# Products of zeros in the array's waits of the first three passes, and two start-up loads that swap queues

## What was changed

The load of batch 0 is written out: its tokens and its 192 context columns stay on SP's queue, its 64 repeated context columns go to ScalarE's queue, second behind the vectors. The broadcast rows, which were second on ScalarE's queue, go to SP's queue behind the mask. A helper, keep_warm(n), issues n products of a 128x128 block of maskb[0] with 256 columns of it, which are zeros, into o_bank, where nothing reads them. It is called at nine places: 5 products once maskb is cleared and the vectors are in, 5 once the moments of batch 0 are done, 4 after the first transposes, 4 and 5 in the second pass, 2, 3, 3 and 1 in the third.

```diff
-            load(0)
+            sp.dma_start(x_all[:, 0:TT, :], x_t[:, 0:TT, :]).then_inc(batch_in[0], 16)
+            sp.dma_start(c_in[0][:, :, 0:DC], c_t[:, 0:TT, :]).then_inc(batch_in[0], 16)
             sp.dma_start(wlat_raw, ...)
             sp.dma_start(wctx_raw, ...)
             load(1)
             sp.dma_start(mask_all[:, :], ...)
+            sp.dma_start(row_b[:, :, :], rows.rearrange("(o r) d -> o r d", o=1).broadcast_to([P, 4, D])
+                         ).then_inc(rows_in, 16)
             sp.dma_start(wo_raw, ...)
...
+            def keep_warm(n):
+
+                for _ in range(n):
+                    pe.matmul(o_bank[:, 0:N], maskb[0][:, 0:P], maskb[0][:, 0:N], start=True, stop=True)
+
             def first_pass():
                 lat_transposes(0)
                 ctx_transposes(0)
+                keep_warm(4)
             def second_pass():
                 pe.wait_ge(wlat_lo_s, 1)
...
                 ctx_transposes(1)
+                keep_warm(4)
                 lat_transposes(1)
+                keep_warm(5)
                 q_transposes(0)
             def third_pass():
+                keep_warm(2)
                 k_transposes(0, 0)
...
                 scores(0, 6)
+                keep_warm(3)
                 q_transposes(1)
+                keep_warm(3)
                 prob_transposes(0, 0)
+                keep_warm(1)
                 lat_transposes(2)
                 prob_transposes(0, 2)
...
+            pe.wait_ge(setup_p, 2)
             pe.wait_ge(vecs_in, 16)
+            keep_warm(5)
+            pe.wait_ge(mv_ready, 1)
+            keep_warm(5)
             first_pass()
...
             act.dma_start(vecs_sb[:, :], vecs).then_inc(vecs_in, 16)
-            act.dma_start(row_b[:, :, :], rows.rearrange("(o r) d -> o r d", o=1).broadcast_to([P, 4, D])
-                          ).then_inc(rows_in, 16)
+            act.dma_start(c_in[0][:, :, DC:DC + DH], c_t[:, 0:TT, P:DC]).then_inc(batch_in[0], 16)
```

## The program it belongs to

```python
def xattn(x, latents, mask, ...):          # x: context (16, 256, 192); latents: (16, 256, 256)
    xn, ln = layernorm(x), layernorm(latents)
    q = ln @ Wq.T
    k, v = split(concat([xn @ Wkv.T, ln @ Wlkv.T], axis=1))
    qn, kn = rmsnorm(q, qn_g) * SCALE, rmsnorm(k, kn_g)      # per head, 4 heads of 64
    attn = softmax(where(full_mask, qn @ kn.T, -max))
    return (attn @ v) @ Wo.T + bo

def ffn(x, ...):
    light_out = feed_forward(x, light...)                    # hidden 128
    scores = coor_descent(x @ routing_token, k, 50 iterations, eps=1)
    top 256 of the tokens -> feed_forward(., heavy...)       # hidden 1024
    return light_out + heavy_out

x = x + xattn(ctx_768, layernorm(x), mask, ...)
x = x + ffn(layernorm(x), ...)
```

## The kernel as it stood

| what | value |
|---|---|
| time, median of 3 runs | 613.49 us (613.18 to 613.5) |
| profiled execution | 613.23 us, span 611.4 us |
| PE busy | 575.6 us (94%) |
| DVE busy | 489.2 us (80%) |
| ACT busy | 383.0 us (63%) |
| POOL busy | 341.1 us (56%) |
| chain that ended last | PE 70%; POOL 13%; DVE 10%; ACT 3%; issue 2%; DMA 1% |
| first row broadcast (row_b), issue to landing | 512 KB, 6.1 us |

### Profiler output for the unedited kernel

The page is one execution under the profiler, slowest core; times in us unless marked ns, Lnnn a source line. Parts: engine busy times, 40 slices in busy tenths (PEclk is TensorE's granted clock), DMA queues, the critical chain, the costliest instruction groups (busy, mean ns, idle before and its releaser), DMA issues.

```text
span 611.4 us, 11325 instructions
## 1 busy us (share of the span) xinstructions
PE 575.6 (94%) x3828; PEld 462.7 (76%) x3828; DVE 489.2 (80%) x1301; ACT 383.0 (63%) x804; POOL 341.1 (56%) x373
## 2 busy tenths in 40 slices
PE   1798999999999999999999998899999999999996
PEld 1566667767777777767777775689899898999986
DVE  3668899999999999999999978578988756556354
ACT  2568878778777777777677675555454445445452
POOL 1659899989989988888888976240100101011000
PEclk9989999999999999999999999999999999999999
DMA  8500101101100100110100000000000031010011
GB/s 296 172 6 31 35 2 35 36 2 35 35 8 29 35 23 14 35 34 2 35 2 2 1 2 2 0 1 2 1 0 1 2 103 35 0 34 0 34 36 34
DMA packets 20032, 18.26 MB, mean 30 GB/s; under 512 B 5136, under 2 KB 18960, under 8 KB 19984
## 3 DMA queue, kind: packets, MB, share of 16 engines
q1 hardware_dynamic: 19696, 17.04, 8.8%
q10 hardware_dynamic: 288, 0.60, 0.4%
HBM read 13.45 MB, written 4.19 MB: 29 GB/s over the span
## 4 chain that ended last, share of the span: by engine, by line
PE 70%; POOL 13%; DVE 10%; ACT 3%; issue 2%; DMA 1%; SPq 0%; DVEq 0%; ACTq 0%; POOLq 0%
PE bank L440 17%; PE bank L264 16%; PE bank L424 16%; PE bank L387 6%; PE bank L372 5%; POOL prob L1327 4%; POOL rr L1314 4%; DVE prob L677 2%; PE bank L322 1%; POOL lnT_lo L1290 1%; DVE probT L684 1%; PE bank L349 1%; PE bank L413 1%; DMA c_in<-in_ctx_in 1%; POOL kc L1320 1%
## 5 line engine op out<-in xcount | busy, mean ns | idle before, releaser
L1106 ACT ACTIVATE prob<-prob,mn 128x512 f32<-128x512 f32 x128 | 93.0, 727 | 34.6 <-DVE mn L677 34.5
L1327 POOL TENSOR_SCALAR prob<-prob,rden 128x512 f32<-128x512 f32 x128 | 106.0, 843 | 12.6 <-DVE rden L690 12.6
L1234 ACT ACTIVATE prob<-bank,vecs_sb 128x512 f32<-128x512 f32 x72 | 49.6, 689 | 90.1 <-PE bank L424 89.5
L677 DVE CUSTOM_DVE_ANT_0 prob<-bank,maskb 128x512 f32<-128x512 f32 x128 | 84.2, 685 | 19.7 <-PE bank L264 19.0
L1418 POOL TENSOR_TENSOR x_all<-x_all,row_b 128x1024 f32 x8 | 19.5, 2433 | 143.1 <-DVE qk L829 143.1
L845 DVE TENSOR_TENSOR h_lo<-prob,h_hi 128x512 fp32r<-128x512 f32 x72 | 56.7, 789 | 50.0 <-ACT h_hi L1239 48.6
L440 PE MATMUL bank<-w_hi,h_hi 128*128 128x256 f32 x288 | 82.5, 286 | 0.5 <-ACT h_hi L1239 0.5
L372 PE MATMUL bank<-vecs_sb,prob 128*128 128x128 f32 x512 | 73.8, 275 | 9.4 <-issue 4.8
L440 PE MATMUL bank<-w_hi,h_lo 128*128 128x256 f32 x288 | 81.3, 282 | 0.0
L440 PE MATMUL bank<-w_lo,h_hi 128*128 128x256 f32 x288 | 81.3, 282 | 0.0
L372 PEld LDWEIGHTS bank<-vecs_sb,prob 128*128 128x128 f32 x512 | 58.0, 140 | 24.1 <-issue 13.9
(11 more groups left out here) (156 smaller groups left out, 1485.3 us busy)
## 6 DMA issues: line engine op xcount, KB each, us to landing
x_all<-in_x SPq DMA_DIRECT2D x16, 256.0 KB, 2.8
out<-x_all SPq DMA_DIRECT2D x7, 512.0 KB, 3.0
c_in<-in_ctx_in SPq DMA_DIRECT2D x16, 192.0 KB, 2.9
x_all<-in_w SPq DMA_DIRECT2D x2, 1152.0 KB, 11.6
c_in<-in_ctx_in SPq DMA_DIRECT2D x16, 64.0 KB, 3.0
sq<-in_w_lat SPq DMA_DIRECT2D x1, 768.0 KB, 7.6
row_b<-in_rows ACTq DMA_DIRECT2D x1, 512.0 KB, 6.1
prob<-in_w_ctx SPq DMA_DIRECT2D x1, 512.0 KB, 8.4
```

The costliest lines, as they stand in the source:

```text
L677: dve.tensor_tensor_reduce(prob[:, u, :], s_bank[u % 2][:, :], maskb[t % 2][:, :], 1.0, BIG, ALU.add, ALU.min, mn[:, u:u + 1]).then_inc(s_ ...
L1106: act.activation(prob[:, u, :], prob[:, u, :], ACT.Exp, bias=mn[:, u:u + 1], scale=-1.0, accum_out=den[:, u:u + 1]).then_inc(e_done, 1)
L1234: act.activation(h_raw[m % 3], bank[4 + m % 3][:, :], ACT.Gelu, bias=vh[:, 4 + m:5 + m]).then_inc(gelu_done, 1)
L1327: pool.tensor_scalar(prob[:, u, :], prob[:, u, :], rden[:, u:u + 1], 1.0, ALU.mult, ALU.mult).then_inc(p_ready, 1)
```

## A guess before measuring

The change acts only in the first 50 us, after which the nearly always busy array passes gains on. Gains 2 + 3 + 1.7 = 6.7 us, less 1.6 us, net 5 us: 613.5 - 5 = 608.5 us, range 606.0 to 611.5 us.

## Measured

Change in run time: -0.77%.

The changed kernel took 608.17 us (median of 4 runs, 607.86 to 609.26) against 613.34 us for the kernel before beside it (612.64 to 613.5): 5.17 us less, a ratio of 0.9923 with a 95% interval of 0.9910 to 0.9936. The profiled execution took 607.86 us with a span of 606.0 us, 5.4 us less than the span before.

The account below looks back on a forecast made before the run.

Parts of the forecast that it names:

- A saving in the filling passes reaches the end one for one: After the first 50 us the array is busy nearly all the time, so a gain or loss passes fully to the end.
- The load of the first batch: At the start, the first batch should land about 2.5 us earlier; 2 us taken, as zero products may hold the first transposes.
- The second pass at full rate: In the second pass, 12 wide products save 2.4 us and the first narrow ones 0.6 us, out of 7.24 us.
- The nine zeros of the second pass fit beside waits: In the second pass, nine zero products fit roughly beside waits for VectorE and GpSimd's norms; nothing charged.
- The third pass at full rate: In the third pass, six wide products save 1.2 us and transposes another 0.5 us.
- The seven late zeros: Late in the third pass, they take 3.1 us against 0.89 and 1.11 us idle, delaying latent transposes; 1.6 us charged.
- The way to a slower kernel: Clock stays low, 33 fills cost twice each; load gain remains, some 3 us delay outweighs it: 614.8 us; slower 0.04.

## Afterwards

### Why the prediction came out right, and which of its sizes were off

The prediction was 608.5 us with 606.0 to 611.5 us; 608.17 us was measured. The main cause of the 5.2 us is two shares of about equal size, both in the first 50 us: the first batch starts 2.95 us earlier because two start-up loads swapped queues, which takes a half-megabyte row broadcast from beside its load, and the array runs all the projections of the first two batches at 2.4 GHz, where it ran part of them at 1.2 GHz, because products of zeros fill its waits. With the swap of the loads alone the kernel took 610.06 us, with the zeros alone 609.78 us, against 612.60 us for the kernel before beside them.

- **A saving in the filling passes reaches the end one for one.** Right. The lead of the changed kernel over the kernel before, 5.41 us at the start of the first projection of batch 2, is 5.4 us at the end of the span.

- **The load of the first batch, taken as 2 us.** Right in kind, too small. VectorE's first moments start at 4.77 instead of 7.72 us, and the second pass 2.95 us earlier (16.86 to 13.91). I had charged the early zeros half a microsecond to one against this; they ended at about the time the transposes were ready and cost 0.07 us in this trace (9.84 us against 9.77 us for the start of the transposes with the swap alone). With the 14 early zeros and none behind them they did hold the transposes by 0.6 us, to 10.41 us. What the broadcast did to the load shows in the 192 columns that SyncE issued at 1.23 us in both kernels: 5.3 us to land with the broadcast issued by ScalarE beside them, 3.5 us without it. The Trainium skill, DMA: Bandwidth & Descriptors, section Issuing engines are not separate DMA queues, says that transfers of all issuing engines run on the same 16 engines and interleave. The traces agree, with these 1.8 us. The other 1.2 us of the 2.95 us are the 64 repeated columns, which landed last before (at 7.7 us) and now land at 4.5 us; they lost the broadcast beside them and also went out earlier, on the other queue, and no run parts the two.

- **The second pass at full rate, taken as 3 us.** It gave 2.74 us: from its first product to the context transposes 9.51 us before, 6.77 us now, with wide products of 0.40 instead of 0.63 us. Not all of it is owed to the zeros: with the loads swapped and no zeros the same stretch took 8.25 us, so 1.26 us came without them, as the products there got faster 3.1 us behind the first and not 6.1 us. The early zeros added to that kernel gave 1.5 us in the traces and 0.1 us in the medians (610.06 to 609.98 us). The Trainium skill, TensorE: Matmul & The Clock Gate, section What's actually happening, says that the throttled state is the default and that activity releases it. These traces agree: the wide products run at half rate at the start of the second pass without zeros ahead of them (0.63 us) and at full rate with them (0.40 us), so products of zeros count as activity.

- **The nine zeros of the second pass fit beside waits, taken as no loss.** Here 1.1 us was lost: the lead fell from 5.69 us at the context transposes of batch 1 to 4.59 us at the first key transposes. With the swap alone, without any zero, it fell as well, from 4.21 to 3.12 us, and the second power of the pass on GpSimd took 2.74 us instead of 1.66 us in both kernels. That power ends last, so in these traces the zeros cost nothing on top of it. But they would have cost most of the same: they hold the query transposes of batch 0 to 4.82 us behind the context transposes (3.88 us before), and the last two zeros leave the array only 0.19 us idle before the key transposes. With a power of 1.66 us the loss would by my estimate from these rows still have been 1.10 - 0.19 = 0.9 us. Two lines of GpSimd's timeline, before and after:

```profile
28.92 1.66 POOL L1314 TENSOR_TENSOR rr<-ss,neg_half 128x8 f32<-128x8 f32 x1
30.66 1.04 POOL L1320 TENSOR_TENSOR kc<-kc,rr 128x512 f32<-128x512 f32 x1
```

```profile
23.24 2.74 POOL L1332 TENSOR_TENSOR rr<-ss,neg_half 128x8 f32<-128x8 f32 x1
26.06 1.04 POOL L1338 TENSOR_TENSOR kc<-kc,rr 128x512 f32<-128x512 f32 x1
```

- **The third pass at full rate, taken as 1.7 us.** It gave 2.12 us: 0.85 us in the key transposes and what follows up to the first product (2.08 to 1.23 us), and 1.27 us from there to the seventh score product (11.95 to 10.68 us). That the zeros of the middle are what holds the clock here is shown: without them the granted clock was 0.53 and 0.79 from 25 to 35 us, and the kernel took 609.98 us against 606.69 us with them.

- **The seven late zeros, charged 1.6 us.** They cost 1.30 us in the trace (lead 6.71 to 5.41 us). The step holds, slightly too dear. Without them the kernel took 606.69 us, and the gain over the kernel before was 5.9 us against the changed kernel's 5.2 us, each against the kernel before that ran beside it.

The sum that was measured is 2.95 + 2.74 - 1.10 + 2.12 - 1.30 = 5.41 us against my 2 + 3 + 1.7 - 1.6 = 5.1 us. Gains were 1.1 us larger and losses 0.8 us larger than I wrote, so the closeness of 608.5 to 608.17 is in part two misses that cancel: the load, mis-sized by 0.95 us, and a loss of 1.1 us behind the second pass that no step had, where a slow power on GpSimd and the zeros overlap. A difference of this size is also within what the kernel before alone shows from run to run (spans of 610.4 to 611.9 us), so it is luck in part.

The way to a slower kernel, a clock that stays low while the zeros cost twice as much, was not taken: only the first of the early zeros ran at half rate (some four of the ten that took 6.20 us, an estimate from 0.43 us a product at full rate and twice that at half), and every product of use at full rate. Its price of 614.8 us is not what its terms give either: 613.5 - 2 + 3 is 614.5 us.

### What to carry to other kernels

Where a pipeline's filling passes leave the array waiting and the products behind a wait take 0.63 us where the same ones later take 0.40 us, products of zeros into an unused bank are worth trying, but only in those waits: eleven in the second and at the start of the third pass were worth 1.8 us in the traces (3.3 us in the medians), while seven put where the clock stayed up anyway cost 1.3 us. Place each group by the wait that it fills (zeros at 0.43 us each against 0.87 or 1.11 us of idle time), and check that what stands behind it was not ready. Before that, look at what shares the DMA engines with the first tile; swapping the queues of two start-up loads, one of them a 512 KB broadcast, gave 2.5 us alone, nearly as much as all 33 zero products alone (2.8 us, with the 1.3 us that the late ones cost).

### What was unexpected

- In the traces the two gains give 3.3 and 3.6 us of span alone and 5.4 us together, while the medians add up (2.5 and 2.8 us alone, 5.2 us together). Part of the gap is how a load happened to land in a trace. With the zeros alone the first batch landed early, which gives 0.51 us. In the changed kernel the latent weights landed late (7.10 us of load, 1.48 us cast, 1.76 us for the low part), which hides the 0.43 us of the first transposes at full rate: its second pass starts at 13.91 us, as with the swap alone, and at 13.48 us in the kernel without the late zeros, which is the same up to there.
- When the clock rises differs from trace to trace: 3.1 us behind the first product of the second pass with the swap alone, 6.1 us before. The kernel before itself had spans of 610.4 to 610.8 us where its mean granted clock was 0.996, and 611.1 to 611.9 us where it was 0.993 or 0.994. The same ten zeros at the start took 6.01, 6.20 and 6.73 us in three traces.
- The granted clock reads 1.00 from 15 to 20 us before the change, while wide products there took 0.63 us; only their durations show the lower rate that early.
- One of sixteen GpSimd powers of 128x8 took 2.71 to 2.75 us instead of 1.66 us, in the traces of all five kernels other than the one before, with and without the zeros and with either order of loads. No run shows what slows it; it stays open.
